# 16-head attention: three projections for all heads and placed parts, in place of twelve projections by group

### Which function is being tuned?

```python
def _L1_attn_ref(x, W_Q, W_K, W_V, W_K_prime, W_O, alpha):
    B, T, C = x.shape                       # 8, 512, 128
    q = _heads(x @ W_Q.T, B, T)             # 16 heads of 8
    k = _heads(x @ W_K.T, B, T)
    v = _heads(x @ W_V.T, B, T)
    kp = _heads(x @ W_K_prime.T, B, T)
    scores = jnp.einsum('bhqd,bhkd->bhqk', q, k) / SCALE
    attn = jax.nn.softmax(scores, axis=-1)
    out_std = jnp.einsum('bhqk,bhkd->bhqd', attn, v)
    scores_p = jnp.einsum('bhqd,bhkd->bhqk', q, kp) / SCALE
    attn_p = jax.nn.softmax(scores_p, axis=-1)
    out_p = jnp.einsum('bhqk,bhkd->bhqd', attn_p, v)
    out = alpha * out_std + (1.0 - alpha) * out_p
    out = out.transpose(0, 2, 1, 3).reshape(B, T, C)
    return out @ W_O.T
```

### What does the change do?

q, k and k' are each projected once for all 16 heads (128 rows: head, channel). ScalarE rounds each result to fp32r (`near`) and VectorE subtracts (`left`). For group 0, two products with a 0/1 matrix (`place`) put the rows of q and of k where the 32-row blocks want them, with copies out by ScalarE; for k' of group 0 and everything of groups 1 to 3, SyncE issues transfers from on-chip memory to on-chip memory, 3 for each operand, 30 in all, of 32 rows of 512 values (64 KB) each. The targets `q_max` and `kk` now have a buffer for each group, and are filled with zeros and with the constant rows by GpSimd early on. The projection of k' moves into body 0 and the value projection into body 1. The stirring also changes: one more ahead of the projections, others around the placing, and one ahead of each of the four transposes of `turn_rows`, which is called ahead of this attention and behind it. An activation with Exp on one column is issued ahead of the loop.

```diff
--- before.py
+++ after.py
@@ -54,7 +54,7 @@
 def build(nc, x, wl0, gb, bp, gate, ew_a, ew_u, ew_d, wl1, alpha, wqkv, qks, wo, lngb, fw1, fb1, fw2, fb2,
-          c_mat, c_sel, c_band, c_small, c_rot, out):
+          c_mat, c_sel, c_band, c_small, c_rot, c_place, out):
     ctx = ExitStack()
@@ -88,9 +88,9 @@
         wd_sb = sb("wd_sb", [P, UNITS, D])
-        w1_in = part(3 * 4 * N + 1408, 3, D)
-        w1_sb = sb("w1_sb", [P, 2, D])
-        waug = sb("waug", [P, 3, G, 4, 4, HD])
+        w1_sb = sb("w1_sb", [P, 5, D])
+        place_in = part(3 * 4 * N + 1408, 4, P)
+        place = sb("place", [P, 4, P], F32R)
         alpha_sb = sb("alpha_sb", [P, 2])
@@ -114,7 +114,7 @@
         one = small[:, 17:18]
-        q_low, k_low, kp_low, k_one, kp_one = (small[:, 32 + i:33 + i] for i in range(5))
+        k_ones = small[:, 32:34]
         rot_in = part(3 * 4 * N + 384, 4, T, LD)
@@ -170,10 +170,11 @@
-        rnd = sb("rnd", [P, 2, N], F32R)
-        q_max = sb("q_max", [P, 2, N], F32R)
+        near = sb("near", [P, 3, N], F32R)
+        left = sb("left", [P, 3, N], F32R)
+        q_max = sb("q_max", [P, G, N], F32R)
         q_exp = sb("q_exp", [P, 2, N], F32R)
-        kk = sb("kk", [P, 2, 2, N], F32R)
+        kk = sb("kk", [P, G, 2, N], F32R)
         v_aug = sb("v_aug", [P, T, HEADS, 32])
@@ -266,8 +267,12 @@
         s_proj = signal("s_proj")
-        s_rnd = signal("s_rnd")
-        s_part = signal("s_part")
+        s_ones = signal("s_ones")
+        s_near = signal("s_near")
+        s_placed = signal("s_placed")
+        s_first = signal("s_first")
+        s_left = signal("s_left")
+        s_spread = [[signal(f"s_spread{g}{kind}") for kind in range(3)] for g in range(G)]
         s_aps = signal("s_aps")
@@ -319,9 +324,9 @@
             "moe": [(gate_sb[:], gate), (sel_f, c_sel), (wa_sb[:], ew_a), (wu_sb[:], ew_u), (wd_sb[:], ew_d)],
-            "staged": [(band_f, c_band), (rot_in, c_rot), (qks_sb[:], qks), (w1_in, wl1[:, 0:3, :]),
+            "staged": [(band_f, c_band), (rot_in, c_rot), (qks_sb[:], qks), (place_in, c_place),
                        (alpha_sb[:, 0:1], alpha)],
-            "heads": [(w1_sb[:], wl1[:, 3:5, :])],
+            "heads": [(w1_sb[:], wl1)],
             "local": [(wqkv_sb[:], wqkv), (wo_sb[:], wo),
@@ -338,11 +343,6 @@
         BODIES = EXPS + EXP_AFTER + 6
-        PROJECT_IN = {2: 2}
-        for g in range(1, G):
-            PROJECT_IN |= {16 * g - 12: 3 * g, 16 * g - 5: 3 * g + 1, 16 * g + 2: 3 * g + 2}
...
         ALL_FIVE = -(-2 * (EXPS - EXP_AFTER) // 3) * 3
@@ -351,8 +351,9 @@
         KINDS = (1, 0, 2)
-        def proj_bank(i):
-            return i if i < 2 else 7
+        TERMS = ((0, 0, 1), (0, 1, 0), (0, 1, 0))
+        KIND_BANK = (0, 1, 1)
+        SPREAD = 16 * 3
@@ -434,6 +435,22 @@
                     sp.dma_start(dst, src).then_inc(s_w[use], 16)
+            def spread(g, kind):
...
+                dst = q_max[:, g, :] if kind == 0 else kk[:, g, kind - 1, :]
+                for r in range(3):
+                    src = (near, left)[TERMS[kind][r]]
+                    sp.dma_start(dst[r:P:4, :].bitcast(F32), src[32 * g:32 * g + 32, kind, :].bitcast(F32))\
+                        .then_inc(s_spread[g][kind], 16)
...
+            sp.wait_ge(s_ones, 1)
+            sp.wait_ge(s_near, 3)
+            sp.wait_ge(s_left, 3)
+            spread(0, 2)
+            for g in range(1, G):
+                for kind in KINDS:
+                    spread(g, kind)
             for l in range(LAYERS):
@@ -480,15 +497,15 @@
             pool.tensor_copy(ident_r[:, :], ident)
-            pool.memset(waug[:, :, :, :, :, :], 0.0)
+            pool.tensor_copy(place[:, :, :], place_in[:, :, :])
+            pool.memset(q_max[:, :, :].bitcast(F32), 0.0)
+            for a in range(2):
+                pool.tensor_copy(kk[:, :, a, :], k_ones[:, a:a + 1].unsqueeze(2).to_broadcast([P, G, N]))
             pool.drain()
...
             pool.drain().then_inc(s_zero, 1)
...
-            for i in range(3):
-                for r in range(3):
-                    pool.tensor_copy(waug[:, i, :, :, r, :],
-                                     w1_in[:, i, :].rearrange("p (g j d) -> p g j d", g=G, d=HD))
+            pool.drain().then_inc(s_ones, 1)
...
             pool.tensor_scalar(alpha_sb[:, 1:2], alpha_sb[:, 0:1], -1.0, 1.0, ALU.mult, ALU.add)
@@ -623,14 +640,11 @@
             columns(1, xT[:, :])
-            def rounded(i):
...
-                act.wait_ge(s_proj, i + 1)
-                if i >= 2:
-                    act.wait_ge(s_part, i - 1)
-                act.activation(rnd[:, i % 2, :], ps[:, proj_bank(i), :], ACT.Identity,
-                               bias=(0.0, k_one, kp_one)[KINDS[i % 3]]).then_inc(s_rnd, 1)
+            def rounded(kind):
...
+                act.wait_ge(s_proj, KINDS.index(kind) + 1)
+                act.copy(near[:, kind, :], ps[:, KIND_BANK[kind], :]).then_inc(s_near, 1)
             def shifts(s):
@@ -649,8 +663,20 @@
                                    scale=HD ** -0.5).then_inc(s_exp, 1)
-            for i in range(2):
-                rounded(i)
+            def placed(i):
...
+                act.wait_ge(s_placed, i + 1)
+                dst = (kk[:, 0, 0, :], q_max[:, 0, :])[i]
+                act.activation(dst, ps[:, (2, 6)[i], :], ACT.Identity, bias=(k_ones[:, 0:1], 0.0)[i]).then_inc(s_first, 1)
...
+            rounded(KINDS[0])
+            rounded(KINDS[1])
+            act.wait_ge(s_ones, 1)
+            placed(0)
+            placed(1)
+            rounded(KINDS[2])
+            act.activation(scratch[:, :], zero, ACT.Exp)
             act.wait_ge(s_vone, 1)
@@ -661,8 +687,6 @@
                     shifts(s)
-                if k in PROJECT_IN:
-                    rounded(PROJECT_IN[k])
                 if r == 4 and s >= 1:
@@ -958,18 +982,12 @@
             residual_norm(1, ps[:, 7, :].rearrange("p (t d) -> p t d", t=T), xa, o_rows, xb, xn, s_var, s_rstd, s_rows)
-            def parts(i):
...
-                g, kind = i // 3, KINDS[i % 3]
-                dve.wait_ge(s_rnd, i + 1)
-                if kind == 0 and g >= 2:
-                    dve.wait_ge(s_mps, 2 * (g - 1))
-                if kind and g >= 2:
-                    dve.wait_ge(s_exp, 2 * STEP * (2 * (g - 2) + kind))
-                dst = q_max[:, g % 2, :] if kind == 0 else kk[:, g % 2, kind - 1, :]
-                dve.scalar_tensor_tensor(dst, rnd[:, i % 2, :], (q_low, k_low, kp_low)[kind],
-                                         ps[:, proj_bank(i), :], ALU.mult, ALU.add).then_inc(s_part, 1)
+            def remainder(kind):
...
+                dve.wait_ge(s_near, KINDS.index(kind) + 1)
+                dve.tensor_tensor(left[:, kind, :], ps[:, KIND_BANK[kind], :], near[:, kind, :].bitcast(F32), ALU.subtract)\
+                    .then_inc(s_left, 1)
             def maxima(n):
@@ -978,7 +996,7 @@
                 dve.wait_ge(s_aps, n + 1)
-                c = 32 * j + 24 + s % 2
+                c = 32 * j + 3 + 4 * (s % 2)
                 dve.tensor_reduce(mx[:, s % 2, qt, c:c + 1], ps[:, 3 + n % 3, :], AX.X, ALU.max,
@@ -998,15 +1016,15 @@
             dve.wait_ge(c_heads, 1)
-            for i in range(2):
-                parts(i)
+            remainder(KINDS[0])
+            remainder(KINDS[1])
             for k in range(BODIES):
                 s, r = k // STEP - 1, k % STEP
+                if k == 1:
+                    remainder(KINDS[2])
                 if k < EXPS:
...
                     maxima(2 * k + 1)
-                if k - 1 in PROJECT_IN:
-                    parts(PROJECT_IN[k - 1])
                 if r == 7 and s >= 1:
@@ -1200,9 +1218,11 @@
         def _(pe):
-            def turn(src, dst, rows=None, count=0):
+            def turn(src, dst, rows=None, count=0, idle=None):
                 for t in range(T):
+                    if idle is not None:
+                        stir(idle, 1)
                     if rows:
@@ -1273,7 +1293,7 @@
             def turn_rows(k, src):
-                turn(src, ps[:, 0, :], s_rows, tiles_before(k)).then_inc(s_turned, 1)
+                turn(src, ps[:, 0, :], s_rows, tiles_before(k), idle=5).then_inc(s_turned, 1)
             stir(0, 10)
@@ -1328,16 +1348,14 @@
             turn_rows(1, xn)
-            stir(5, 2)
+            stir(5, 3)
             pe.wait_ge(s_cols, 1)
...
             pe.wait_ge(s_w["heads"], LOADED["heads"])
-            def project_heads(i):
...
-                g, kind = i // 3, KINDS[i % 3]
-                pe.matmul(ps[:, proj_bank(i), :], waug[:, kind, g, :, :, :].rearrange("p j r d -> p (j r d)"),
-                          xT[:, :], start=True, stop=True).then_inc(s_proj, 1)
+            def project_heads(kind):
...
+                pe.matmul(ps[:, KIND_BANK[kind], :], w1_sb[:, kind, :], xT[:, :], start=True, stop=True).then_inc(s_proj, 1)
             def scores_for_maxima(n):
@@ -1345,17 +1363,22 @@
                 if n % 16 == 0:
```

(61 more changed lines are left out.)

### What did one profiled run look like?

The page is one execution under the profiler, slowest core; times in us unless marked ns, Lnnn a source line. Parts: engine busy times, 40 slices in busy tenths (PEclk is TensorE's granted clock), DMA queues, the critical chain, the costliest instruction groups (busy, mean ns, idle before and its releaser), DMA issues.

```text
span 374.7 us, 6044 instructions; the slowest of 8 cores (369.5 to 374.7 us)
## 1 busy us (share of the span) xinstructions
PE 313.9 (84%) x2232; PEld 171.4 (46%) x2232; DVE 237.5 (63%) x636; ACT 182.3 (49%) x363; POOL 91.1 (24%) x104
## 2 busy tenths in 40 slices
PE   0798999989999999999999889776768976776973
PEld 0574445534434433434443434444647533455742
DVE  2922752478887887888860168888443885765334
ACT  1543042111377777778777314545563563666201
POOL 1622254080000000000000024555420466272010
PEclk9999989989999999999999999899689996998867
DMA  7995000000000000000000001110000111000000
GB/s 163 274 301 206 0 1 3 1 0 2 0 0 2 3 0 2 0 3 0 2 2 0 3 0 28 30 30 16 2 0 2 28 28 31 14 2 3 0 15 14
DMA packets 5645, 11.30 MB, mean 30 GB/s; under 512 B 1472, under 2 KB 2880, under 8 KB 5488
## 3 DMA queue, kind: packets, MB, share of 16 engines
q1 hardware_dynamic: 5184, 10.35, 9.7%
q10 hardware_dynamic: 432, 0.57, 0.6%
HBM read 8.82 MB, written 0.26 MB: 24 GB/s over the span
## 4 chain that ended last, share of the span: by engine, by line
PE 58%; DVE 13%; ACT 10%; issue 10%; DVEq 4%; POOLq 2%; POOL 2%; DMA 1%; ACTq 0%
PE ps L1389 9%; PE ps L1351 7%; PE ps L1215 6%; PE ps L1377 4%; ACT l_p L741 4%; PE ps L1339 4%; PE ps L1464 3%; PE ps L1559 3%; PE ps L1533 3%; PE ps L1299 3%; PE ps L1312 3%; PE ps L1505 2%; PE ps L1493 2%; POOLq L462 2%; PE ps L1398 1%
## 5 line engine op out<-in xcount | busy, mean ns | idle before, releaser
L982 DVE TENSOR_REDUCE mx<-ps 128x1 fp32r<-128x512 f32 x128 | 81.0, 684 | 15.4 <-PE ps L1351 15.2
L649 ACT ACTIVATE arena<-ps 128x512 f32<-128x512 f32 x128 | 69.7, 597 | 17.1 <-PE ps L1377 15.2
L1215 PE MATMUL ps<-calm 128*128 128x512 bf16 x210 | 57.3, 395 | 0.7 <-DVE ln_ve L806 0.7
L499 POOL TENSOR_TENSOR ln_rs<-ln_ve,small 128x2 f32<-128x2 f32 (+1 forms) x10 | 8.3, 825 | 193.8 <-DVE ln_ve L806 148.0
L1389 PE MATMUL ps<-arena,v_aug 128*32 128x256 f32 x512 | 40.3, 390 | 2.9 <-ACT oT L670 2.9
L741 ACT ACTIVATE l_p<-ps,l_nb,l_sc 128x128 f32<-128x128 f32 x64 | 23.4, 468 | 25.3 <-DVE l_nb L1117 25.2
L1351 PE MATMUL ps<-kk,q_max 32*128 32x512 f32 x128 | 34.6, 494 | 0.3 <-DVE mx L982 0.2
L1215 PEld LDWEIGHTS ps<-calm 128*128 128x128 bf16 x210 | 18.6, 101 | 28.2 <-issue 12.0
L531 POOL TENSOR_TENSOR rn<-ssq,small 128x8 f32<-128x8 f32 x16 | 26.0, 1640 | 20.7 <-DVE ssq L1072 20.7
L1464 PE MATMUL ps<-wqkv_sb,hT 128*128 128x512 f32 x48 | 26.9, 648 | 3.2 <-ACT hT L681 1.8
L1377 PE MATMUL ps<-q_exp,kk 32*128 32x512 f32 x128 | 28.0, 407 | 0.0
(11 more groups left out here) (234 smaller groups left out, 537.3 us busy)
## 6 DMA issues: line engine op xcount, KB each, us to landing
arena<-x SPq DMA_DIRECT2D x4, 448.0 KB, 10.1
arena<-arena SPq DMA_DIRECT2D x14, 128.0 KB, 2.3
wqkv_sb<-wqkv SPq DMA_DIRECT2D x1, 1536.0 KB, 14.8
fw_sb<-fw SPq DMA_DIRECT2D x1, 682.0 KB, 14.0
wa_sb<-ew_a SPq DMA_DIRECT2D x1, 640.0 KB, 10.5
wd_sb<-ew_d SPq DMA_DIRECT2D x1, 640.0 KB, 13.0
arena<-c_rot SPq DMA_DIRECT2D x1, 512.0 KB, 11.8
wo_sb<-wo SPq DMA_DIRECT2D x1, 512.0 KB, 15.4
```

Source lines behind the costliest of these rows:

```text
L649: act.activation(prob[:, w % 3, 2 * jp + i, :], ps[:, exp_bank(m), :], ACT.Exp, scale=HD ** -0.5).then_inc(s_exp, 1)
L982: dve.tensor_reduce(mx[:, s % 2, qt, c:c + 1], ps[:, 3 + n % 3, :], AX.X, ALU.max, negate=True).then_inc(s_amax, 1)
L1215: pe.matmul(ps[:, bank, :], calm[:, 0:P], calm[:, :], start=True, stop=True)
```

### How long did it take before?

| | |
|---|---|
| time, median of 3 (lowest to highest) | 375.24 us (374.83 to 375.45) |
| the profiled execution: its own time | 377.3 us |
| its span on the slowest core (all 8 cores) | 374.7 us (369.5 to 374.7) |
| TensorE busy | 313.9 us, 84% |
| VectorE busy | 237.5 us, 63% |
| ScalarE busy | 182.3 us, 49% |
| GpSimd busy | 91.1 us, 24% |
| the 16-head attention | about 81 to 216 us of the span |

### What did the forecast say?

It took TensorE to bound the loop, busy 25.3 of 26.0 us. Sum: 375.2 - 8.5 (projections) + 0.2 (placing against clock) + 0.9 (stirs behind the loop) + 0.2 (waits), about 368.0 us, range 365.0 to 371.0.

### What happened to the run time?

Change in run time: -1.6%.

| | before | after |
|---|---|---|
| time, median (lowest to highest), same chip | 375.03 us (374.74 to 375.45), 4 runs | 369.22 us (368.12 to 369.58), 4 runs |
| ratio, 95% interval | | 0.9839 (0.9814 to 0.9864) |
| the profiled execution: its own time; its span | 377.3; 374.7 us | 368.12; 366.6 us |
| TensorE, VectorE, ScalarE busy | 313.9, 237.5, 182.3 us | 303.2, 232.1, 177.6 us |

The kernel is 5.8 us faster, by the interval 5.1 to 7.0 us (1 minus its ends, times 375.03). The profiled pair shows more, 8.1 us between the spans: the execution profiled before took 2.3 us more than the median of its kernel, which is above the highest of the four, and the one after 1.1 us less. One of the five executions of the last experiment (379.98 us) had the cores of one die at a lower mean clock (0.87 to 0.88), and its ratio leaves this one out.

A forecast was written before the change was run, and what follows sets the result against it.

The forecast's parts named there:

- The mechanism: In the loop: what leaves the queue of TensorE, the limit there, shortens the kernel until VectorE binds; net 8.5 us less.
- Eight projections' worth off the queue: In the loop: ten projections of about 1.06 us removed (10.6 us), two of about 1.05 us added (2.1 us); net 8.5 us less.
- longer waits: With TensorE's queue shorter, its waits for maxima and for `oT` grow a little: 0.2 us allowed.
- VectorE behind TensorE throughout: In the loop: VectorE keeps its maxima of 0.68 us each but loses its `parts`, so it stays behind TensorE.
- The loop term: In the loop: net 8.5 us less from the projections, against 0.2 us allowed for longer waits.
- a clock gain of 0.8 us: Ahead of the loop: two projections took 3.23 us where 2.1 is the later pace; stirring between transposes recovers some 0.8 us.
- the placing: Ahead of the loop: one eviction of about 0.6 us and a product more than before; 0 to +0.4 us counted.
- Four stirs between transposes: Behind the loop: eight stirs already last until the rows are there, 0.22 us each; four more add 0.9 us.
- off the path: Transfers: 128 KB lands in 2.3 us; thirty of 64 KB keep ahead of groups that follow each other every 25 us.
- The tightest: Among the transfers: k' of group 0, wanted eight bodies (over 10 us) after its rounding.

The follow-up runs named there:

- the last experiment: The changed kernel without the stirring between the transposes, at both calls; 371.64 us (370.55 to 379.98, 5 runs), ratio to the kernel before 0.9869 (0.9829 to 0.9909).

### Why the prediction came true, and where its terms were off

The prediction was 368.0 us in a range of 365 to 371, and the kernel took 369.22 us where the kernel before took 375.03 us (ratio 0.9839, 0.9814 to 0.9864). The mechanism was the one forecast, but that the number came so near is in part luck: the loop gave 1.5 us more than the forecast had for it, and local attention layers that the change does not touch took 2.2 us back on the slowest core.

**The main cause.** In the loop of the attention TensorE issues in order and is the engine with the least idle time, so the ten fp32 projections among its score products stood in everybody's way. The change leaves two products of that size there. The loop fell from 122.0 to 112.2 us on all eight cores. With only TensorE's part of eight projections put back, results unread and everything else as changed, the loop took 119.3 us on all eight cores, so 7.1 of the 9.8 us came back, and the kernel took 378.0 us, ratio 1.0038 (1.0021 to 1.0056) to the kernel before: these 7.1 us are more than the 5.8 us by which the time had fallen.

**Eight projections' worth off the queue.** The forecast took 8.5 us for it, from eight times about 1.06 us. TensorE's products themselves are 7.1 us of the loop. The eight roundings and parts, put back alone, add 2.4 us on cores with an undisturbed clock, where ScalarE's instruction comes onto the chain four times at 0.61 us; both together add 8.8 us, less than the sum of 9.5; why they overlap is not shown. The forecast had put only TensorE in the sum and even allowed 0.2 us for longer waits. That step was wrong: fewer instructions on ScalarE shortened TensorE's waits as well. With VectorE busy 22.0 and ScalarE 19.8 of 26 us, neither was far enough from the limit to be left out. The loop's start, from the first score product to the turning of the first maxima in body 8, gave 0.7 us more (14.1 to 13.35 us), which the forecast had at nothing, counting only products for products. It had VectorE behind TensorE throughout, from a stretch in the middle of the loop. At the start VectorE is the full engine: it is busy with maxima 8.46 of 8.50 us in the changed kernel, and in the kernel before the chain of waits goes over its parts there (0.66 us between two maxima). The loop term was thus 8.3 us where 9.8 were measured; 0.3 of the 9.8 stay open.

**Ahead of the loop.** The forecast balanced a clock gain of 0.8 us against the placing and came to +0.2 us. Both were larger: on six cores of the kernel before the stretch from the first projection to the first score product ran at a granted clock of 0.65 to 0.71, and there the records of the two projections spanned 3.3 to 3.7 us; on the other two cores they spanned 2.0 us at 1.00, and the whole stretch took 3.5 us. The changed kernel takes 4.7 us on every core at 1.00. Placing by two products and a second eviction costs 1.2 us (4.7 against 3.5), and the clock gives 1.3 to 1.6 us back (4.8 to 5.1 against 3.5); net 0.1 to 0.4 us less on those six cores, and 1.2 us more on the other two. Without the stirs between the transposes the changed kernel took 5.7 to 6.3 us there on seven of eight cores, at 0.73 to 0.78. Ahead of it, in the kernel before, TensorE idles 0.84 us, makes three transposes, and idles 0.36 us more; the cores that stayed at 1.00 have the same idle spells, so these allow the fall and do not force it. With stirs in them no core fell, in 32 records of cores in four profiles (the changed kernel and the three with something put back into the loop). The Trainium skill, "TensorE: Matmul & The Clock Gate", Part 1, describes a gate with two rates, half and full, between which the recent activity of the array chooses. The traces agree on the rates, with 0.50 in a stretch wholly at the lower level (core 6 of the kernel with eight more ScalarE and VectorE instructions) and 1.00 on undisturbed cores. They do not bear out activity as the whole account: TensorE was busy 19.67 of 20 us in that stretch and stayed at 0.50.

**Behind the loop.** Four stirs between transposes whose rows were all there: 0.9 us forecast, 0.8 us measured (7.2 to 8.0 us), and 0.8 us came back in the kernel without them.

**The transfers.** They were forecast off the path, and are: each 64 KB landed in 2.1 us and SyncE issued one every 0.62 us, so that group 1 was in place at about 97 us, 11 us before body 16 wanted it, and all thirty were done by 108 us. The tightest, k' of group 0, went out at 87.7 to 89.0 us and landed at about 91.1 us, 5.3 us before body 8 wanted it. No wait of TensorE in the loop goes to them. The Trainium skill, "DMA: Bandwidth & Descriptors", section "Anatomy of one DMA — SWDGE (gpsimd) path", gives a fixed cost of about 2 us, mostly completion, for transfers that GpSimd issues. These went out by SyncE, and the 2.1 us for 64 KB beside 2.3 us for 128 KB show about the same.

**What took a part of the gain back.** Stretch by stretch the median core gained 8.1 us (372.2 to 364.05 us), the forecast's sum was 7.2, and the measured time fell by 5.8 us. What the forecast left out is the 157 us behind the attention, which the change does not touch. In the kernel before they took 156.6 to 159.5 us by core, after it 157.4 to 161.7 us. The longest of these, and so the slowest core, has a different pattern of granted clock: in the changed kernel core 1 had 0.83 in the stretch of 20 to 30 us behind the output projection and 1.00 in the next, and took 157.7 us; core 7 had 1.00 and then 0.83 and took 161.7 us. Where a spell of the low clock meets these layers differs from core to core with the same instructions, and their length goes with it: in six profiles, cores whose first six stretches of 10 us were granted 1.00, 1.00, 1.00, 0.83, 1.00 and 0.66 took 161.5 to 162.1 us, and no other core took over 159.9 us. The changed kernel had one such core, the kernel before none, the one with TensorE's part put back five. What picks the pattern is not shown, and that later and earlier starts of the layers shift it is argued only; how much of the difference between 8.1 and 5.8 us is this, and how much is that the execution profiled before was 2.3 us over its median, stays open.

### What carries over to other kernels?

In a loop in which one engine issues in order and is busy over 95% of the time, moving work out of its queue pays nearly its full length, here 7.1 us for 8.2 us on the chain; but count the partner instructions on engines at 75 to 85% too, for they bring their own waits (2.4 us here). Look at the start of a pipelined loop by itself: an engine with time to spare in the middle can be the full one there (VectorE here, 8.46 of 8.50 us). Transfers within the core's memory that are wanted 7 us or more after their issue cost the loop nothing here, at 2.1 us each: no engine waited for them, and the large VectorE and ScalarE instructions took 686 and 598 ns as against 684 and 597 before, so data for later rounds can be laid out by them, and only the first round needs a quick way, which cost 1.2 us here. Fill short idle spells of TensorE ahead of fp32 products, and only those: between transposes with rows still to come the stirs earned 1.5 us, between transposes whose rows were there they cost 0.8 us.

### What did the runs show of the hardware that was not expected?

- Two more instructions a few times in the loop brought the clock down; by what mechanism is not shown. With eight ScalarE and eight VectorE instructions of 0.73 to 0.75 us more, and not one more on TensorE, five of eight cores had a spell at the lower level inside the loop, one for most of the time from 150 us on (granted 0.50 from 160 to 210 us), and the kernel took 401 us, the median of five executions (399 to 407 us); with eight TensorE products added as well, it took 377 us in its one execution and the loop stayed at 1.00. The stretch ahead of the fall had TensorE busy 4.87 of 5 us; on a core that stayed at 1.00 it was 4.44 of 5 us at the same place, so the busy share of a stretch did not tell which core would fall.
- At the lower level the loop's TensorE was busy 19.7 of 20 us and still stayed there: 107 matmul records in 20 us against 179.
- Without a change to their instructions the 157 us of local attention layers took from 156.6 to 162.1 us by core, and the longest of these times came with one pattern of granted clock each time.
